# A graph convolution with a row-normalised 8192 x 8192 matrix: other transfers and sums for the blocks that are only summed, and a seventh accumulator

## The diff under test

Far blocks of a strip become one run of their full width (up to 12 blocks). A load of it takes 128 whole matrix rows, with one, two or four of their column quarters, in one transfer of all 128 partitions, issued by SP alone. Its sums are taken in pieces of up to 1,024 elements on ACT or whole on DVE, one sum for each matrix row and load, and are put into the strip's fold through a mask. The folding matmul now writes into the bank that the projection uses, and the freed bank becomes a seventh accumulator. The planner prices a load by its packets, adds ACT's issue time, lets DVE take a sum when more than one load waits (three before), and allows a larger backlog of blocks; the loads of x follow the finished use of their buffer.

```diff
-RUN = 4
+STARTS = (0, 4, 8, 12)
+WIDTH = 4
-NACC = 6
+NACC = 7
-BACKLOG = 20
-HELP = 3
-US_PER_MB = {1: 4.2, 2: 3.5, 3: 3.2, 4: 3.0}
-US_LAND = 2.0
-US_BLOCK = 3.45
-US_FOLD, US_MIX, US_DEGREE, US_SCALE = 0.9, 0.9, 0.4, 2.4
-US_FETCH_LAG = 1.0
+BACKLOG = 32
+HELP = 1
+PIECE = 1024
+US_LAND = 2.5
+US_BLOCK = 3.5
+US_ISSUE = 0.75
+US_FOLD, US_MIX, US_DEGREE, US_SCALE = 1.6, 0.9, 0.4, 2.4
+US_MIX_LAG = 1.0
...
+        if kept:
+            self.parts = list(range(NQ))
+            self.elements = SUB * width * P
+            self.splits = SUB
+        else:
+            together = 4 if width <= 4 else 2 if width <= 8 else 1
+            self.parts = [(a, q, together) for a in range(NQ) for q in range(0, NQ, together)]
+            self.elements = together * width * P
+            self.splits = -(-self.elements // PIECE)
+    def us(self):
+        packet = 4 * P * self.width
+        return 1.06 * P * 4 * self.elements / packet * (packet / 27200 + 0.018) / 16
...
-            far.append([Run(g, a, min(RUN, G - a), False, True) for a in beyond])
+            far.append([Run(g, beyond, G - beyond, False, True)] if beyond < G else [])
...
-                    fetched_at = max(fetched_at, raw_free_at[n % RAW] + US_FETCH_LAG, dma - 5.0)
+                    fetched_at = max(fetched_at, raw_free_at[n % RAW])
                     put(fetched_at, "fetch", n)
-                    dma = max(dma, t - step) + US_PER_MB[run.width] * run.width / 4
+                    dma = max(dma, t - step) + run.us()
+                    if run.kept:
+                        act = max(act, t - step) + US_ISSUE
...
-                        put(pe - 5.0, "again_x", arg)
+                        put(max([t - 4.0] + [at + 0.01 for at in stored_at[-2:-1]]), "again_x", arg)
...
+    adj_rows = adj.rearrange("(a g p) (q e) -> g a p q e", a=NQ, g=G, p=P, q=NQ)
...
+        def load_rows(eng, n):
+            run, part = loads[n]
+            a, q, together = part
+            first, past = run.first * P, (run.first + run.width) * P
+            to = raw[n % RAW][:, 0:run.elements].rearrange("p (q e) -> p q e", q=together)
+            eng.dma_start(to, adj_rows[run.strip, a][:, q:q + together, first:past]).then_inc(raw_in[n % RAW], 16 * NQ)
...
                     raw_free(sp, e[1])
-                    load_quadrants(sp, e[1], (0, 1))
+                    if loads[e[1]][0].kept:
+                        load_quadrants(sp, e[1], (0, 1))
+                    else:
+                        load_rows(sp, e[1])
...
-                if e[0] == "fetch":
+                if e[0] == "fetch" and loads[e[1]][0].kept:
                     raw_free(act, e[1])
                     load_quadrants(act, e[1], (2, 3))
...
-                    nc.scalar.activation(junk[:, sums % 2, 0:run.width * P], rows_of(n)[:, u], ACT.Copy,
-                                         accum_out=to).then_inc(act_summed, 1)
+                    nc.scalar.activation(junk[sums % 2][:, 0:run.elements // run.splits], rows_of(n)[:, u], ACT.Copy,
+                                         accum_out=sum_home(n)[:, u:u + 1]).then_inc(act_summed, 1)
...
+                        nc.vector.tensor_tensor(
+                            out=near_sums[:, g % KEEP, slots, :].rearrange("p (a u) -> p a u", u=SUB),
+                            in0=far_sum[:].unsqueeze(2).broadcast_to([P, NQ, SUB]),
+                            in1=in_quadrant[:].unsqueeze(1).broadcast_to([P, NQ, SUB]),
+                            op=ALU.mult).then_inc(far_spread, 1)
...
-                        last = nc.tensor.matmul(fold[Q * q:Q * (q + 1), 0:SUB], same_row[:],
+                        last = nc.tensor.matmul(aux[Q * q:Q * (q + 1), 0:SUB], same_row[:],
```

More of the change, by code:

```diff
@@ L51, in __init__ @@
         for g in range(G):
[L52 to L56, removed]
-            far.append([Run(g, a, min(RUN, G - a), False, True) for a in beyond])
-            again.append([Run(g, a, min(RUN, G - a), True, False) for a in beyond])
+            split = max(a for a in STARTS if a <= g)
+            lower.append([Run(g, a, b - a, True, True) for a, b in zip(STARTS, STARTS[1:]) if b <= split])
+            band.append([Run(g, a, min(WIDTH, last_kept[g] + 1 - a), True, True)
+                         for a in range(split, last_kept[g] + 1, WIDTH)])
+            beyond = last_kept[g] + 1
+            far.append([Run(g, beyond, G - beyond, False, True)] if beyond < G else [])
+            again.append([Run(g, a, min(WIDTH, G - a), True, False) for a in range(beyond, G, WIDTH)])
         self.near_runs = [len(lower[g]) + len(band[g]) for g in range(G)]
-        self.far_runs = [len(far[g]) for g in range(G)]
+        self.far_slots = [sum(len(r.parts) // NQ * r.splits for r in far[g]) for g in range(G)]
         for g in range(G):
@@ L63, in __init__ @@
                 r.number = k
-            for k, r in enumerate(far[g]):
-                r.number = k
-        self.has_again = [bool(again[g]) for g in range(G)]
         again = [r for g in range(G) for r in again[g]]
         rows_left = [G] * G
-        sums_left = [NQ * (len(lower[g]) + len(band[g]) + len(far[g])) for g in range(G)]
+        sums_left = [sum(len(r.parts) for r in lower[g] + band[g] + far[g]) for g in range(G)]
         self.loads = []
@@ L106, in end_session @@
             s = holder.pop(i)
-            s["end"] = len(self.blocks) - 1
             if not rows_left[i]:
@@ L145, in __init__ @@
                 if self.loads[n][0].summed:
-                    to_sum.append([n, SUB])
+                    to_sum.append([n, self.loads[n][0].splits])
             if dma <= t and raw_busy[len(self.loads) % RAW] is None:
@@ L151, in __init__ @@
                         g += 1
[L152 to L155, removed]
+                    if len(hidden_at) < min(g + 1, G) and not (hidden_at and (not hidden_at[-1] or hidden_at[-1] > t)):
+                        put(t, "x", len(hidden_at))
+                        dve_jobs.append((t + 12, 2.2, "normalise", len(hidden_at)))
+                        hidden_at.append(None)
                         dma += 1.2
@@ L174, in __init__ @@
                     n = len(self.loads)
-                    fetched_at = max(fetched_at, raw_free_at[n % RAW] + US_FETCH_LAG, dma - 5.0)
+                    fetched_at = max(fetched_at, raw_free_at[n % RAW])
                     put(fetched_at, "fetch", n)
-                    dma = max(dma, t - step) + US_PER_MB[run.width] * run.width / 4
+                    dma = max(dma, t - step) + run.us()
+                    if run.kept:
+                        act = max(act, t - step) + US_ISSUE
                     raw_busy[n % RAW] = {k for k, on in (("turn", run.kept), ("sum", run.summed)) if on}
-                    self.loads.append((run, part))
+                    self.loads.append((run, run.parts[part]))
                     flight.append((dma + US_LAND, n))
                     part += 1
-                    if part == NQ:
+                    if part == len(run.parts):
                         run = None
@@ L223, in __init__ @@
                     put(t, "sum", n, None)
-                    dve = max(dve, t - step) + 0.14 + self.loads[n][0].width * B / 960
+                    dve = max(dve, t - step) + 0.14 + self.loads[n][0].elements / 960
                     done(n, "sum", dve)
@@ L235, in __init__ @@
                         bank_free.append((act, s["bank"], s))
+                    elif what == "hidden":
+                        hidden_at[arg] = act
                     elif what == "finish":
+                        put(max([t - 4.0] + [at + 0.01 for at in stored_at[-2:-1]]), "again_x", arg)
                         put(act, "add", arg)
-                        put(act + 4.0, "store", arg)
+                        stored_at.append(max([act + 4.0] + stored_at[-1:]))
+                        put(stored_at[-1], "store", arg)
                 elif to_sum:
@@ L241, in __init__ @@
                     n = x[0]
-                    put(t, "sum", n, SUB - x[1])
-                    act = max(act, t - step) + 0.22 + self.loads[n][0].width * P / 1200
+                    r = self.loads[n][0]
+                    put(t, "sum", n, r.splits - x[1])
+                    act = max(act, t - step) + 0.2 + r.elements / r.splits / 1200
                     x[1] -= 1
@@ L276, in __init__ @@
                     s = holder[i]
+                    s["end"] = len(self.blocks)
                     put(t, "block", len(self.blocks))
@@ L331, in gcn_kernel @@
         parked_rows = [row_of[k] for k in parks]
-        raw = [sb(f"raw{k}", [P, SUB * RUN * P]) for k in range(RAW)]
+        raw = [sb(f"raw{k}", [P, SUB * WIDTH * P]) for k in range(RAW)]
         pool_t = sb("pool", [P, POOL * SUB, M, Q])
@@ L336, in gcn_kernel @@
         parked = sb("parked", [P, len(parked_rows), B])
-        near_sums = sb("near_sums", [P, KEEP, max(plan.near_runs), M])
-        far_sums = sb("far_sums", [P, KEEP, NQ * max(plan.far_runs), SUB])
```

(56 more changed lines are left out.)

23 lines of the change are left out of this document (9 added, 14 removed).

## The computation

```python
# x: (8192, 128), adj: (8192, 8192), W: (128, 128), all float32
h = jnp.maximum(_layernorm(x, axis=-1), 0.0)
A_hat = adj + jnp.eye(8192)
d_inv_sqrt = jnp.sum(A_hat, axis=1) ** (-0.5)
A_norm = d_inv_sqrt[:, None] * A_hat * d_inv_sqrt[None, :]
out = x + jax.nn.relu(A_norm @ (h @ W.T))
```

## Baseline

| what | value |
|---|---|
| median of 3 runs | 1377.26 us |
| profiled execution | 1378.94 us, its span 1377.1 us |
| mean granted TensorE clock | 0.874 |
| PE busy | 979.8 us (71%) |
| ACT busy | 735.5 us (53%) |
| DVE busy | 655.4 us (48%) |
| bytes moved, mean rate | 363.79 MB, 264 GB/s |
| PE: blocks waiting for transposes (L711 <- L615) | 213.1 us |
| SP: issue waiting for ACT's sums | 269.5 us |

### Its profile

The page is one execution under the profiler, slowest core; times in us unless marked ns, Lnnn a source line. Parts: engine busy times, 40 slices in busy tenths (PEclk is TensorE's granted clock), DMA queues, the critical chain, the costliest instruction groups (busy, mean ns, idle before and its releaser), DMA issues. The chain is left out here.

```text
span 1377.1 us, 12645 instructions
## 1 busy us (share of the span) xinstructions
PE 979.8 (71%) x2305; PEld 432.6 (31%) x2305; DVE 655.4 (48%) x982; ACT 735.5 (53%) x2470; POOL 129.4 (9%) x343
## 2 busy tenths in 40 slices
PE   0014054755858788698787867977859999989987
PEld 0001021322323333243333323423324444444443
DVE  0303314363343654666555535545646566675630
ACT  6877887877878887787685445556520000000001
POOL 0101101011010110110110101001001000000001
PEclk9956576878779899899998988988979999999999
DMA  9999999999999999998999698999989999999951
GB/s 276 335 316 272 297 278 295 336 316 261 307 283 289 335 338 290 255 309 228 287 312 229 157 224 193 228 221 208 222 219 256 259 301 290 285 307 285 279 134 54
DMA packets 251359, 363.79 MB, mean 264 GB/s; under 512 B 27920, under 2 KB 107920, under 8 KB 251280
## 3 DMA queue, kind: packets, MB, share of 16 engines
q1 hardware_dynamic: 134928, 185.72, 50.8%
q10 hardware_dynamic: 116352, 177.26, 47.2%
HBM read 358.68 MB, written 4.19 MB: 263 GB/s over the span
## 5 line engine op out<-in xcount | busy, mean ns | idle before, releaser
L711 PE MATMUL acc<-pool,S 128*128 128x512 f32 x2048 | 959.2, 631 | 252.7 <-DVE pool L615 213.1
L615 DVE STREAM_TRANSPOSE pool<-raw 128x512 f32<-128x512 f32 (+3 forms) x760 | 615.5, 866 | 532.0 <-POOL raw L512 219.3
L569 ACT ACTIVATE junk<-raw 128x512 bf16<-128x512 f32 (+3 forms) x1164 | 657.9, 566 | 283.7 <-DMA raw<-adj 172.9
L711 PEld LDWEIGHTS acc<-pool,S 128*128 128x128 f32 x2048 | 412.0, 204 | 777.8 <-issue 737.1
L569 ACT ACTIVATION_READ_ACCUMULATOR junk<-raw 128x1 f32 x1164 | 217.1, 186 | 0.0
L589 ACT ACTIVATE fin<-aux,factor 128x128 f32<-128x128 f32 x64 | 18.3, 368 | 340.7 <-PE aux L732 233.6
L512 POOL TENSOR_TENSOR raw<-raw,ident 128x32 f32<-128x32 f32 x256 | 56.2, 251 | 620.6 <-DMA raw<-adj 620.6
L722 PE MATMUL fold<-near_sum,same_row 128*32 128x4 f32 x128 | 4.1, 189 | 115.6 <-DVE near_sum L654 115.6
L722 PEld LDWEIGHTS fold<-near_sum,same_row 128*32 128x32 f32 x128 | 2.7, 117 | 128.1 <-DVE near_sum L654 125.1
L528 POOL TENSOR_TENSOR factor<-degree,minus_half 128x4 f32<-128x4 f32 x16 | 16.3, 1018 | 229.9 <-DVE degree L660 162.3
L732 PE MATMUL aux<-wT,total 128*128 128x128 f32 x128 | 20.7, 313 | 20.1 <-DVE total L681 14.2
(11 more groups left out here) (20 smaller groups left out, 25.4 us busy)
## 6 DMA issues: line engine op xcount, KB each, us to landing
raw<-adj SPq DMA_DIRECT2D x560, 256.0 KB, 8.8
raw<-adj ACTq DMA_DIRECT2D x560, 256.0 KB, 9.5
raw<-adj SPq DMA_DIRECT2D x72, 192.0 KB, 7.8
raw<-adj ACTq DMA_DIRECT2D x72, 192.0 KB, 9.1
raw<-adj SPq DMA_DIRECT2D x72, 128.0 KB, 6.0
raw<-adj ACTq DMA_DIRECT2D x72, 128.0 KB, 6.8
raw<-adj SPq DMA_DIRECT2D x72, 64.0 KB, 4.1
raw<-adj ACTq DMA_DIRECT2D x72, 64.0 KB, 4.6
```

Of the source, the lines that this page charges most:

```text
L569: nc.scalar.activation(junk[:, sums % 2, 0:run.width * P], rows_of(n)[:, u], ACT.Copy, accum_out=to).then_inc(act_summed, 1)
L615: last = nc.vector.transpose(to, of)
L711: last = nc.tensor.matmul(acc[s["bank"]][:], S[:, j, t, :], pool_t[:, SUB * home + t].rearrange("p m r -> p (m r)"), start=k == s["begin"] ...
```

## Expected

The prediction took adj fetching (DMA) as the bound up to about 700 us, and PE as tight as DMA from 1200 us. Its sum was 1377 - 32 - 5 - 3, about 1337 us, between 1303 and 1385 us.

## On the chip

The kernel now needs 6.3% less time.

The kernel after takes 1288.95 us, the median of 4 runs (1281.59 to 1296.11), beside 1376.77 us for the kernel before on the same chip. The ratio is 0.937, with a 95% interval of 0.931 to 0.943: 88 us faster, where 40 us had been predicted.

A forecast was written before the change was run, and what follows sets the result against it.

The forecast's parts named there:

- the first stage: Up to about 700 us: bound by fetching adj, transfers holding the 16 DMA engines all the time; the change acts here.
- The new transfers of the summed-only (far) blocks: First stage: 82 MB take 275 us at 298 GB/s, 229 us at 358; at most some 46 us leave, 32 taken.
- the narrow ends: First stage: 18 summed-only blocks in packets of 512 to 1,536 bytes were to vanish into rows of up to 6 KB.
- ACT's relief: Halving 312 or so sums frees about 55 us of ACT, mostly off the path; perhaps 5 us as sooner freed buffers.
- The planner and the accumulator: Other stages: the new order and seventh accumulator may take out some of PE's waits near the end, some 3 us.
- The strongest other side: Summed-only loads: one SP queue holding only 270 GB/s costs 29 us more; end near 1405 us; slower by over 1%: 0.17.

## Looking back

### Why the prediction was wrong

It forecast the right side and less than half of the size: 40 us against 88, and 1288.95 us lies under the range of 1303 to 1385 us. Two things made the 88 us, about half each. The transfers of the blocks that are only summed now cover all 128 partitions in one transfer (415 GB/s in place of about 350): with the old planner's constants and fetch rule these transfers and their sums gave 47 us. The new planner gave 47 us by itself, most likely because the two halves of a load, issued by two engines, are issued closer together; while one half is carried alone the rate is 213 GB/s. The prediction had 37 us for the first and 3 us for the second.

**What bounds the kernel.** That the first stage is bound by the fetching of adj was right: the change gained 50 us in the first eight strips. But the prediction took a DMA share near 1.0 for a full DMA. In windows of 100 us of the two kernels the share was 0.96 to 1.04 while the rate went from 215 to 359 GB/s; the engines can be busy with slow packets.

**The new transfers of the summed-only (far) blocks, 32 us, at most 46.** This term was mis-sized because its bound was wrong. It took 358 GB/s, the best slice of the kernel before, as the best there is. That is what four transfers of 32 partitions reach when both queues carry (357 GB/s between 32 and 40 us). One transfer of 128 partitions had a mean of 385 GB/s with rows of 2 KB and of 415 GB/s with rows of 6 KB. The new transfers and sums with the old planner's constants and fetch rule, and six accumulators, took 1325.9 us against 1372.5, 47 us faster; 32 us and ACT's 5 had been forecast for them.

**The cause named for it** was the narrow ends, that is packet length. Going back to runs of up to four blocks alone, still in whole-partition transfers, cost 26 us (1314.9 us), so a part of it was right. The larger lever was the shape of the transfer: cutting each far load into two transfers of 64 partitions, both by SP, cost 138 us (1426.5 us), with rows and queue unchanged. The rate fell from 415 to 232 GB/s and a packet of 6,144 bytes took 436 instead of 238 ns. This is the main cause of what the new transfers gained: one transfer covers all 128 partitions, so that no half of them is carried alone. The Trainium skill, page "SBUF — State Buffer", section "Door 1: The DMA port swizzle", says why: partitions 0 to 63 reach only 8 of the 16 ports of the memory and 64 to 127 the other 8, each half with an asymptote of 218 GB/s, and all 128 reach 436 GB/s. The trace agrees in the ratio, and the 415 GB/s lie below the second figure; the 232 GB/s lie 6% above the first, and there the measurement decides.

**ACT's relief, 5 us.** The prediction counted some 312 sums for these blocks; there were 384, in 96 loads, and they became 216. ACT did lose 94 us of busy time, and the length of its sums was off the path: with the far sums cut in two, 154 more on ACT and 11 loads more on DVE, the time was 1287.95 us, unchanged.

**The planner and the accumulator, 3 us.** This is the step that failed worst. The new planner alone, with the old transfers, sums and six accumulators, was 47 us faster (1325.1 us), about half of the gain. Of its constants, the backlog of 32 alone gave 0 us, the one that lets DVE sum more gave 7 us alone. The likeliest of what remains, not tried alone, is where it puts the fetches in ACT's list. Before, ACT issued the upper half of a kept load a median of 5.2 us after SP had issued the lower half in strips 12 to 15, with the new planner 2.9 us; in strips 0 to 11 it was 0.8 to 1.2 us and became 0.01 us. Where one queue carries alone the rate is about 213 GB/s, where both carry the same it is about 350. From strip 11's factor to strip 15's, one queue carried alone for 166 of 309 us before and for 94 of 285 us with the new planner; no change of the other three kinds lowered that below 148 us (a larger backlog, more sums on DVE, the new transfers alone). The prediction looked for waits of PE and left the 215 GB/s between 800 and 900 us out of its working; no change of transfers acted there, but their time of issue did.

**The strongest other side,** that a single queue holds only 270 GB/s, was wrong for whole transfers: the single queue gave the highest rate seen, 415 GB/s. For halves it would have been near, 232 GB/s. Sharing each far load between SP and ACT, in halves issued together, took 1358.6 us, 70 us more than the change. Not the number of queues but the span of partitions in a transfer decided it: with both halves in the one queue the time was longer still. Why two halves of 64 partitions issued together carried only 270 GB/s (20 to 40 us), and four transfers of 32 partitions 357 GB/s (32 to 40 us), stays open.

### What to carry to other kernels

Compare GB/s of a stretch with the rate of one transfer that covers all 128 partitions (415 GB/s here), and not with the best slice of the profile at hand: a DMA share near 1.0 was seen at 215 GB/s too. Bring a load in one transfer over all partitions where its layout allows it; two halves cost 70 us here even when they were issued together. Where a load has to come in parts over two queues, look at the issue times of both engines and at the bytes of each queue: while one queue carried alone the rate was about 213 GB/s instead of about 350. When a change alters a planner's constants, treat them as a change of their own and size them apart.

### What the runs showed of the hardware

- One transfer of 128 partitions carried a mean of 415 GB/s with rows of 6 KB and of 385 GB/s with rows of 2 KB; halves of 64 partitions, one behind the other in one queue, carried 232 GB/s with the same 6 KB rows.
- Four transfers of 32 partitions from two queues carried 357 GB/s where both queues moved the same bytes (32 to 40 us) and 213 GB/s where one moved nearly all (895 to 901 us). By the Trainium skill, page "SBUF — State Buffer", section "Can I just issue two DMAs to hit both halves?", two transfers at once, one at partition 0 and one at partition 64, gain only 6% over one. The rows here show more: two halves of 64 partitions issued together by two queues carried 270 GB/s, 16% more than the 232 of one queue, and the four transfers of 32 partitions two thirds more than one queue alone. The measurement decides.
- The DMA share doesn't show this: it was near 1.0 at 213 GB/s and at 357 GB/s, and the time of a packet of 2,048 bytes was 166 and 94 ns in these stretches.
- Doubling the number of sums of the far loads cost nothing (1287.95 against 1288.95 us, with DVE taking 11 loads more), although ACT was 75 to 84% busy in the first 200 us.
